# Two stages of a six-stage decoder rearranged: the state space stage on eight PSUM banks, and routed heads with gathered expert matrices

## The edit

In the state space stage all eight PSUM banks become one table of uses. Two of the gate projections move ahead of the low-rank projections and two behind the first turn (a transpose of a batch's first block). The softplus is split into a series part and a closing part, the four groups get buffers of their own, ScalarE takes its exponentials and logarithms in runs, and the last group closes inside the scan loop. Of the next batch, two input projections and convolutions are issued before this batch's output projection, and its normalisation behind the third convolution. One piece of the broadcast rows (c_all 8 to 11), now used as a softplus buffer first, is loaded after the softplus. In the routed heads stage the block-diagonal matrices of all experts lie in device memory, and two indirect transfers fetch those chosen; the loop over batches is unrolled, with the next batch's dot products, logits and choice woven between the steps of this one, six PSUM banks instead of four, and a semaphore for each expert's routing weights.

```diff
-        e_sp, ln_sp, ser_sp = [work[:, 0:2, :], work[:, 6:8, :]], work[:, 2:4, :], work[:, 4:6, :]
+        e_sp = [work[:, 2 * g:2 * g + 2, :] for g in range(4)]
+        ln_sp = [more[:, 0:2, :], c_all[:, 8:10, :]]
+        ser_sp = [scaled_sb[:, 1, :, :, :].rearrange("p i t n -> p i (t n)"), more[:, 2:4, :]]
...
-        proj = s.ps("proj", [P, 2, BANK])
-        dbx_ps = s.ps("dbx", [P, 2, 2 * BANK])
-        y_ps = s.ps("y", [P, 2, BANK])
+        proj = s.ps("proj", [P, 8, BANK])
+        dbx_ps = proj[:, 2:6, :].rearrange("p (a i) n -> p a (i n)", a=2)
+        y_ps = proj[:, 6:8, :]
...
+        first = [("in", 0), ("in", 1)]
+        rest = ([("in", m) for m in range(2, NBLK)] + [("gate", 0), ("gate", 1), ("x", 0), ("dt", 0), ("dt", 1), ("bc", 0), ("dt", 2), ("bT", 0)]
+                + [("dt", m) for m in range(3, NBLK)] + [("gate", m) for m in range(2, 6)] + [("turn", 0), ("gate", 6), ("gate", 7)]
+                + [("turn", m) for m in range(1, NBLK)])
+        uses = [(0,) + use for use in first]
+        for b in range(BATCH):
+            uses += [(b,) + use for use in rest]
+            uses += [(b + 1,) + use for use in first] if b + 1 < BATCH else []
+            uses += [(b, "out", t) for t in range(TB)]
+        place = {use: j for j, use in enumerate(uses)}
+        banks = {"in": (0, 1, 5, 7, 6, 2, 3, 4), "x": (5,), "dt": (7, 6, 3, 0, 1, 5, 7, 6), "bc": (2,), "bT": (4,), "gate": (0, 1, 2, 3, 4, 5, 6, 7),
+                 "turn": (0, 1) * (NBLK // 2), "out": (6, 2, 3, 4)}
...
+                sp.wait_ge(dt_ready, NBLK // 2 * (b + 1))
+                rows(c_all[:, 8:12, :], NSTATE + 8, 4, c_in[2])
...
+                if blk == 0 and j < 2:
+                    taken(pe, (b, "gate", 3 if j == 0 else 5))
...
+            def gates(b, ms):
+                pe.wait_ge(gate_half, 16 * b + 16)
+                for m in ms:
+                    project(b, "gate", m, NBLK + m)
+
...
             for b in range(BATCH):
-                pe.wait_ge(x_in, 16 * b + 16)
-                for m in range(NBLK):
+                for m in range(2, NBLK):
                     project(b, "in", m, m)
+                gates(b, (0, 1))
...
-                pe.wait_ge(gate_half, 16 * b + 16)
-                for m in range(NBLK):
-                    project(b, "gate", m, NBLK + m)
+                gates(b, range(2, 6))
                 turn(NBLK * b)
-                start = NBLK * DUOS * b
+                gates(b, (6, 7))
...
+                        if g == end - 1 and b + 1 < BATCH:
+                            pe.wait_ge(x_in, 16 * (b + 1) + 16)
+                            project(b + 1, "in", 0, 0)
                         sums(g - 1)
-                sums(start + NBLK * DUOS - 1)
+                sums(end - 1)
+                if b + 1 < BATCH:
+                    project(b + 1, "in", 1, 1)
                 for t in range(TB):
+                    if t == 0:
+                        pe.wait_ge(y_done, NBLK * b + NBLK - 1)
                     out = bank(b, "out", t)
-                    if t == 0:
-                        pe.wait_ge(y_done, NBLK * b + NBLK)
                     for k in range(NBLK):
+                        if t == 0 and k == NBLK - 1:
+                            pe.wait_ge(y_done, NBLK * b + NBLK)
                         mm = pe.matmul(out, gate[:, k, t * P:(t + 1) * P], w_out_sb[:, k, :],
                                        start=(k == 0), stop=(k == NBLK - 1))
...
+                biased(3)
+                for g in range(1, NBLK // 2):
+                    exponential(g)
+                    for m in (2 * g + 2, 2 * g + 3):
+                        if m < NBLK:
+                            biased(m)
+                for g in range(1, NBLK // 2):
+                    logarithm(g)
+                for m in range(2, 6):
+                    gated(b, m)
...
-                act.wait_ge(dt_ready, NBLK // 2 * (b + 1))
+                gated(b, 6)
...
+                    if g < start + 4:
+                        act.wait_ge(dt_ready, NBLK // 2 * b + g - start + 1)
...
+                    if g == start + 1:
+                        act.wait_ge(dt_ready, NBLK // 2 * b + 3)
...
+                if b + 1 < BATCH:
+                    smooth(b + 1, 0)
+                    smooth(b + 1, 1)
...
+            def series(b, g):
+                e, ser = e_sp[g], ser_sp[g % 2]
+                dve.wait_ge(exp_done, NBLK // 2 * b + g + 1)
+                link(dve.tensor_scalar(ser, e, -1 / 4, 1 / 3, ALU.mult, ALU.add))
+                link(dve.tensor_tensor(ser, ser, e, ALU.mult))
+                link(dve.scalar_tensor_tensor(out=ser, in0=ser, scalar=-1 / 2, in1=e,
+                                              op0=ALU.add, op1=ALU.mult))
+                link(dve.scalar_tensor_tensor(out=ser, in0=ser, scalar=1.0, in1=e,
+                                              op0=ALU.add, op1=ALU.mult))
+
...
+            conv(0, 0)
+            conv(0, 1)
+            for b in range(BATCH):
+                for m in range(2, NBLK):
+                    conv(b, m)
+                    if m == 2 and b:
+                        norm(b - 1)
+                series(b, 0)
+                softplus(b, 0)
+                dve.wait_ge(dt_ready, NBLK // 2 * b + 1)
+                dt_u(NBLK * b)
+                series(b, 1)
+                series(b, 2)
+                softplus(b, 1)
+                softplus(b, 2)
+                series(b, 3)
+                start, end = NBLK * DUOS * b, NBLK * DUOS * (b + 1)
+                dve.wait_ge(proj_full, at(b, "gate", NBLK - 1) + 1)
+                for g in range(start, end):
+                    blk, j, n = parts(g)[1:]
+                    if g == start + 2:
+                        softplus(b, 3)
+                    scan(g)
+                    if j == 2 and blk:
+                        finish(n - 1)
+                finish(NBLK * b + NBLK - 1)
+                if b + 1 < BATCH:
+                    conv(b + 1, 0)
+                    conv(b + 1, 1)
+                dve.wait_ge(res_in, 16 * b + 16)
...
+            sp.dma_start(rows[0][:, :, :], x_in[0]).then_inc(x_loaded[0], 16)
+            sp.dma_start(route_sb[:, 0, :], w_route[:, 0, :]).then_inc(route_in[0], 16)
+            sp.dma_start(b_route_sb[:, :], b_route.partition_broadcast(P)).then_inc(small_in, 16)
+            sp.dma_start(lane_sb[:, :], lane).then_inc(small_in, 16)
+            for e in range(1, EXPERTS):
+                sp.dma_start(route_sb[:, e, :], w_route[:, e, :]).then_inc(route_in[e], 16)
+            sp.dma_start(rows[1][:, :, :], x_in[1]).then_inc(x_loaded[1], 16)
+            sp.dma_start(w3_sb[:, :, :], w3).then_inc(w3_in, 16)
+            sp.dma_start(b3_sb[:, :], b3.partition_broadcast(P)).then_inc(small_in, 16)
+            for b in range(2, BATCH):
+                sp.dma_start(rows[b][:, :, :], x_in[b]).then_inc(x_loaded[b], 16)
...
+            turn(0)
+            sum_up(0)
+            for b in range(BATCH):
+                pe.wait_ge(picked[b % 2], 16 * TOP * (b // 2 + 1))
+                taken(pe, "xT", b, TB - 1)
+                ups(b, 0)
+                for g in range(KD):
+                    if g + 1 < KD:
+                        ups(b, g + 1)
+                    if g == 0:
+                        pe.wait_ge(gated, TOP * (b + 1))
+                    out = bank("down", b, g)
+                    for k in range(TOP):
+                        taken(pe, "up", b, TOP * g + k)
+                        mm = pe.matmul(out, pick[:, b % 2, k, P + 1:2 * P + 1], hid[:, TOP * (g % 2) + k, :], start=(k == 0), stop=(k == TOP - 1))
+                    mm.then_inc(full, 1)
+                pe.wait_ge(w3_in, 16)
+                for t in range(TB):
+                    out = bank("out", b, t)
+                    taken(pe, "down", b, KD - 1)
+                    for k in range(KD):
+                        mm = pe.matmul(out, yT[:, k, t * P:(t + 1) * P], w3_sb[:, k, :], start=(k == 0), stop=(k == KD - 1))
+                        if (t, k) == SUM_AFTER and b + 1 < BATCH:
+                            sum_up(b + 1)
+                    mm.then_inc(full, 1)
+                if b + 1 < BATCH:
+                    turn(b + 1)
...
+            for b in range(BATCH):
+                pool.wait_ge(row_ready, b + 1)
+                if b >= 2:
+                    pool.wait_ge(full, uses.index(("down", b - 2, KD - 1)) + 1)
+                for k in range(TOP):
+                    pool.indirect_dma_start(pick[:, b % 2, k, :], None, picks, bass.IndirectOffsetOnAxis(ap=row[:, k:k + 1], axis=0),
+                                            bounds_check=EXPERTS * P - 1).then_inc(picked[b % 2], 16)
...
+            def dot(b, e):
+                if e == 0:
+                    dve.wait_ge(x_loaded[b], 16)
+                    if b >= 2:
+                        dve.wait_ge(sums_full, b - 1)
+                if b == 0:
+                    dve.wait_ge(route_in[e], 16)
```

(213 more changed lines are left out.)

338 lines of the change are left out of this document (90 added, 248 removed).

## What the kernel has to compute

```python
_L0_attn_ref (state space; I = 1024 inner channels, N = 16 states, R = 128):
    proj = einsum('blh,ph->blp', x, in_proj_w);  h_in, gate = split(proj, 2)
    u = silu(causal_conv_4_taps(h_in, conv_w) + conv_b)
    ssm = einsum('bli,pi->blp', u, x_proj_w);  ts, Bm, Cm = split(ssm, [R, R + N])
    dt = softplus(einsum('blr,ir->bli', ts, dt_proj_w) + dt_proj_b)
    dA = exp(dt[..., None] * -exp(A_log));  dBx = (dt * u)[..., None] * Bm[:, :, None, :]
    h = scan along l of h[l] = dA[l] * h[l - 1] + dBx[l]
    y = einsum('blin,bln->bli', h, Cm) + D * u
    return einsum('bli,hi->blh', y * silu(gate), out_proj_w)

_L1_ffn_ref (routed heads; 8 experts, 2 chosen for a whole batch, 16 heads of 32):
    logits = x.reshape(b, -1) @ switch_w.T + switch_b
    gate, top_idx = top_k(softmax(logits), 2)
    h = gelu(einsum('bhsd,bkfd->bkhsf', xh, w1[top_idx]) + b1[top_idx])
    o = einsum('bkhsf,bkdf->bkhsd', h, w2[top_idx]) + b2[top_idx]
    return (x + (o * gate).sum(over k)) @ w3.T + b3

x is (4, 512, 512); six stages, each x = layernorm(x + stage(x)):
state space, latent attention, experts, linear attention, causal attention, routed heads
```

## Where the time went without the edit

| | before |
|---|---|
| median of 3 runs, us | 4689.99 (4688.23 to 4692.52) |
| time of the profiled execution, us | 4688.69 |
| its span in the profile, us | 4686.9 |
| mean granted TensorE clock, share of full speed | 0.95 |
| busy share: PE, DVE, ACT, POOL | 90%, 51%, 41%, 30% |
| state space: scan loops of batches 0 and 1 end; first scans of batch 1 | 295.5 us and about 615 us; 425.2 us |
| routed heads: first instruction | 4390.9 us |
| routed heads, batch 0: eighth dot product ends, first expert matmul | 4425.1 us, 4440.6 us |

### Its profile

The page is one execution under the profiler, slowest core; times in us unless marked ns, Lnnn a source line. Parts: engine busy times, 40 slices in busy tenths (PEclk is TensorE's granted clock), DMA queues, the critical chain, the costliest instruction groups (busy, mean ns, idle before and its releaser), DMA issues. The chain is left out here.

```text
span 4686.9 us, 43707 instructions
## 1 busy us (share of the span) xinstructions
PE 4213.8 (90%) x15383; PEld 2130.0 (45%) x15383; DVE 2396.9 (51%) x3386; ACT 1921.9 (41%) x4143; POOL 1392.4 (30%) x750
## 2 busy tenths in 40 slices
PE   7998999999979999999999999985996997999445
PEld 3654645636534444444444444443653443444222
DVE  5866857757634444444444444442001253666565
ACT  5947939839523333333333333331221111555211
POOL 1843826808622222222222222220332100000000
PEclk9999999999989999999999999996998998999777
DMA  3001001010031111111110111106333201000200
GB/s 120 1 36 46 1 37 45 12 62 1 10 120 44 44 39 33 55 33 33 33 55 33 33 37 42 33 17 249 59 67 97 97 18 75 1 30 10 120 36 18
DMA packets 57472, 226.49 MB, mean 48 GB/s; under 512 B 8176, under 2 KB 9968, under 8 KB 44976
## 3 DMA queue, kind: packets, MB, share of 16 engines
q1 hardware_dynamic: 47088, 202.84, 12.0%
q0 software_dynamic: 8736, 20.45, 2.4%
q10 hardware_dynamic: 1440, 0.45, 0.0%
HBM read 179.15 MB, written 44.56 MB: 48 GB/s over the span
## 5 line engine op out<-in xcount | busy, mean ns | idle before, releaser
L914 POOL TENSOR_TENSOR lat_prob<-lat_prob,lat_inv 128x1024 f32<-128x1024 f32 x256 | 479.5, 1894 | 1345.3 <-DVE lat_inv L950 1345.3
L853 ACT ACTIVATE lat_prob<-lat_score,lat_nmax 128x1024 f32<-128x1024 f32 x256 | 285.3, 1115 | 449.1 <-DVE lat_nmax L945 448.9
L463 DVE TENSOR_TENSOR_SCAN ssm_w_in<-ssm_work,ssm_dbx 128x512 f32<-128x512 f32 x342 | 398.4, 1208 | 110.5 <-issue 85.2
L763 PE MATMUL lat_proj<-lat_probT,lat_kv 128*128 128x512 f32 x1024 | 453.0, 595 | 0.0
L427 POOL TENSOR_TENSOR ssm_w_in<-ssm_w_in,ssm_c_all 128x1024 f32<-128x1024 f32 x171 | 404.5, 2366 | 156.0 <-DVE ssm_w_in L463 154.0
L956 DVE COPY lat_probT<-lat_turned 128x512 f32<-128x512 f32 x256 | 176.8, 691 | 466.2 <-PE lat_turned L799 466.2
L380 ACT ACTIVATE ssm_scaled<-ssm_dtuT,ssm_bT 128x128 f32<-128x128 f32 x1280 | 389.9, 389 | 24.6 <-PE ssm_dbx L256 24.5
L945 DVE TENSOR_REDUCE lat_nmax<-lat_score 128x1 f32<-128x1024 f32 x256 | 301.5, 1219 | 137.0 <-PE lat_score L787 137.0
L393 ACT ACTIVATE ssm_work<-ssm_dt,ssm_a 128x512 f32<-128x512 f32 x512 | 332.3, 711 | 7.9 <-DVE ssm_w_in L463 5.1
L266 PE MATMUL ssm_y<-ssm_w_in,ssm_id 128*128 128x512 f32 x684 | 321.1, 593 | 0.0
L799 PEld LDWEIGHTS lat_turned<-lat_id,lat_prob 128*128 128x128 f32 x2048 | 239.1, 142 | 168.9 <-issue 87.8
(11 more groups left out here) (312 smaller groups left out, 6423.9 us busy)
## 6 DMA issues: line engine op xcount, KB each, us to landing
lat_w_query<-in_lat_query SPq DMA_DIRECT2D x32, 512.0 KB, 3.3
lat_w_rank<-in_lat_rank SPq DMA_DIRECT2D x32, 448.0 KB, 3.2
ssm_c_all<-bc_rows SPq DMA_DIRECT2D x12, 1024.0 KB, 6.7
lat_w_wide<-in_lat_wide SPq DMA_DIRECT2D x32, 384.0 KB, 3.0
lat_fold_o<-folds SPq DMA_DIRECT2D x24, 512.0 KB, 3.6
moe_up_w<-in_moe_up SPq DMA_DIRECT2D x8, 1408.0 KB, 20.2
ssm_w_in<-in_ssm_in SPq DMA_DIRECT2D x5, 2048.0 KB, 7.7
rou_route<-in_route SPq DMA_DIRECT2D x8, 1024.0 KB, 13.7
```

The lines of the kernel that those rows point to most:

```text
L463: dve.tensor_tensor_scan(h[g % RING][:, i, :], decay[g % RING][:, i, :], source, 0.0, ALU.mult, ALU.add).then_inc(h_ready, 1)
L763: mm = pe.matmul(out, kv[:, b % 2, k, :], probT[:, h, k, :], start=(k == 0), stop=(k == KT - 1))
L853: act.activation(prob[:, q % 2, h, :], score[:, h, :, :].rearrange("p a n -> p (a n)"), ACT.Exp, bias=nmax[:, q, h:h + 1], accum_out=total ...
L914: pool.tensor_tensor(prob[:, q % 2, h, :], prob[:, q % 2, h, :], inv[:, q, h:h + 1].broadcast_to([P, CTX]), ALU.mult).then_inc(scaled, 1)
```

## Measured

New time over old: 0.9722, so faster.

| | before | after |
|---|---|---|
| median, us | 4689.11 (4 runs, 4686.17 to 4692.52) | 4558.18 (4 runs, 4554.46 to 4565.16) |
| ratio to before | | 0.9722, 95% interval 0.9705 to 0.9739 |
| span in the profile, us | 4686.9 | 4558.9 |
| state space, to the first issue of the next stage, us | 1292.5 | 1264.8 |
| the four stages between, us | 3098.4 | 3100.7 |

The change saves 130.9 us of the median and 128.0 us of the span: 102.7 us in the routed heads, 27.7 us in the state space stage, and the stages between, which the change does not touch, took 2.3 us more.

A forecast was written before the change was run, and what follows sets the result against it. The prediction took both stages to wait on chains across engines, not on one busy engine. From 4690 us it subtracted 96 us for the routed heads and 44 us for the state space, giving 4550 us, range 4520 to 4590.

The forecast's parts named there:

- Routed heads, forecast 96 us: Routed heads stage: dot products beside matmuls and gathers instead of building save three periods by 25 us, plus 21 us: 96 us.
- periods of about 40 us: Routed heads: a batch's period falls from about 65.5 us to about 40 us, counted as three periods saved by 25 us.
- the two ends: Routed heads: 21 us saved at the stage's two ends, including batch 0's last dot product ending 6 us earlier.
- State space, forecast 44 us: State space stage: three batch borders give 12 us each and the first prelude 8 us, 44 us in all.
- forecast 14: State space borders: early gate and input projections and fewer ScalarE table loads bring the first scan about 14 us earlier.
- forecast 8: State space, batch 0: the first prelude becomes 8 us shorter.
- the last 40 us ahead of the first scan: State space border before the change: softplus fills the last 40 of 89.5 us from the next convolution to the first scan.
- what the scan loop gives back: State space scan loop: softplus group moved into it and late broadcast rows give back 2 us at each border.
- The strongest case for slower: Scan loop late by 0.6 us in each of 256 steps, giving back 154 us: about 4704 us; chance of slower 0.02.

## Looking back

### Why the prediction was right, and where a term was off

- **The main cause of the gain.** Of 128.0 us of the span 102.7 us come from the routed heads, and most of that from weaving: the next batch's eight dot products (about 18 us of VectorE) lie beside this batch's matmuls. With the weaving alone undone (dot products, logits and choice of a batch behind the normalisation of the one before) the stage took 261.2 us instead of 193.4 us; with the gathers alone undone, so that VectorE built the matrices again, 230.0 us; before, 296.1 us. So the weaving is worth 67.8 us beside the gathers, and the gathers 36.6 us beside the weaving. Without the gathers 66.1 us of the gain stay, without the weaving 34.9 us, so the two add up and hardly touch each other. The semaphore for each expert's weights and the two more PSUM banks were in both runs and were not measured by themselves.
- **Routed heads, forecast 96 us, measured 102.7 us.** The forecast took each of the four batches for 65.5 us, a quarter of the 262 us from the first batch's last dot product to the end, and expected periods of about 40 us (75 us saved) and 21 us less at the two ends. The total was right and its division was not. Before, the periods between the last dot products were 69.2, 68.7 and 68.5 us and the last batch had 55.3 us. After, the periods were 37.4, 34.6 and 39.8 us, so they saved 94.7 us and not 75 us, and the ends saved 8.0 us and not 21 us: 3.9 us up to the first batch's last dot product (forecast 6 us) and 4.1 us in the last batch. The mechanism, dot products beside matmuls and a gather in place of building, was right. The two sizes were off by 20 us and 13 us in opposite directions, and that they nearly cancelled is luck.
- **State space, forecast 44 us, measured 27.7 us.** Two steps came out at their size: at each border the first scan of the next batch came 13.5 us earlier behind the load of the residual rows (forecast 14), and in batch 0 it started at 99.7 us instead of 107.6 us (forecast 8). One reading was short: the forecast gave the softplus the last 40 us ahead of the first scan, but its first instruction on VectorE comes 45.7 us ahead of it in the kernel before.
- **The term that was mis-sized** is what the scan loop gives back. I allowed 2 us a batch for two things together, the closing part of the last softplus group moved into the loop and the broadcast rows loaded after the softplus, and nothing for batch 0. The loop became 5.9 us longer in batch 0 and 6.7, 6.3 and 6.3 us longer in the next three. With only the softplus part moved back ahead of the loop, a batch took 303.6 us instead of 310.3 us and the kernel 4536.7 us instead of 4558.2 us. With only the rows loaded early it took 4559.7 us: they cost nothing that can be told from no difference. The softplus part stands between the second and third pair of scans, where it takes 6.4 us, while GpSimd multiplies at the same time, instead of 3.3 us ahead of the loop. The third pair of scans starts 5.9 us later for it, ScalarE waits 5.6 us for it before it makes the fourth pair's decays, and GpSimd is idle for 3.4 us until the third pair is done. VectorE had been idle for 34 us of the loop's 185 us before the change, and none of the delay disappeared in that. Ahead of the loop it was idle for 2.95 us anyway. By the traces the 5.9 us at the third pair are VectorE's own time in the part; no run separates what ScalarE's wait adds behind it.
- **What balanced.** The loop cost about 19 us more than forecast (5.9, 6.7, 6.3 and 6.3 us, less the 6 us allowed), the first scans brought 1.5 us less, and the untouched stages took 2.3 us more. Against that the heads brought 6.7 us more and the end of the state space stage 4.2 us (from the last load of residual rows to the next stage 42.8 us instead of 47.0 us), for which I had counted nothing. So the span fell by 128.0 us and not by 140 us. The range held the time because terms of both signs were open, not because each term was exact.
- **The strongest case for slower** was a scan loop that is late in every one of its 256 steps, by softplus, rows and banks that are now tied to it, and gives back 154 us. It gave back 25 us, most of it at one place in each batch (5.9 of 7.0 us in the second). The banks shared with the gate projections did not add to it: with the softplus part moved back the loop was 184.7 us long, as before (185.1 us).

What the gain of 13.5 us ahead of the first scan is made of (early input projections, early gate projections, fewer changes of ScalarE's table) was not taken apart; the timelines only show that the first softplus instruction of batch 1 came 79.99 us behind the last scan instead of 83.99 us, and that the rest of the softplus took 36.2 us instead of 45.7 us up to the first scan.

### What to carry to other kernels

When a stage runs its batches one after another, first look for the work of the next batch that needs nothing from this one: weaving a batch's 18 us of dot products, its logits and its choice between the matmuls of the batch before saved 68 us over four batches and removed no instruction. A piece of work that is moved into a pipelined loop can cost its full time there, and that time can be longer than elsewhere: here 5.9 to 6.7 us a batch for a piece of 3.3 us, although its engine was idle for 34 us of the loop. Put it where its engine already waits, here in the 2.95 us ahead of the first scan. Do not take an engine's idle share as room before you have looked at what waits for the moved result. And divide a stage into batches by the distance between the same two events, not by an average over the stage: the last batch was 13 us shorter than the others.

### What the runs showed of the hardware

VectorE's instructions with two inputs in SBUF stretch while GpSimd multiplies. The same sum over 128x1024 took 1.23 us alone and 3.23 us beside it, and the predicated copy 1.35 us and 2.29 us. GpSimd's own multiplication took 3.41 us instead of 2.36 us. A tensor_scalar with one input took 1.96 us beside another multiplication of GpSimd, at 385.40 us, and 0.69 us alone. Timeline of GpSimd in the kernel after, start of batch 1's scan loop:

```profile
412.02 2.36 POOL L484 TENSOR_TENSOR ssm_w_in<-ssm_w_in,ssm_c_all 128x1024 f32<-128x1024 f32 x1 [25.22 <-DVE ssm_w_in L521]
414.33 1.72 POOL L489 TENSOR_TENSOR ssm_dtu<-ssm_dt,ssm_u 128x512 f32<-128x512 f32 x1
416.01 3.41 POOL L484 TENSOR_TENSOR ssm_w_in<-ssm_w_in,ssm_c_all 128x1024 f32<-128x1024 f32 x1
422.84 2.35 POOL L484 TENSOR_TENSOR ssm_more<-ssm_more,ssm_c_all 128x1024 f32<-128x1024 f32 x1 [3.41 <-DVE ssm_more L521]
```

Worked out from these lines and VectorE's, the two engines look as if they took turns. GpSimd's small multiplication ends at 416.05, VectorE's copy 1.2 us behind it (417.26), GpSimd's next multiplication 2.2 us behind that (419.42), and VectorE's sum 1.1 us behind that (420.52): each close to what it takes alone. That is an estimate from these four ends.

The Trainium skill states in "GPSIMD Engine Reference", Specifications, that GpSimd's SBUF interfaces are shared with VectorE, with contention for VectorE instructions in a 2-port perf mode or with two SBUF inputs; the trace agrees, by the durations above. The scans, whose second input lies in PSUM, kept 2.33 us for two beside the same multiplications.

After the longer waits TensorE ran at the lower of its two clocks for a part of the next stretch. The stretches after gathers in the kernel after, the stretch of the matmuls first and its granted clock in the column behind the engines (0.60 and 0.53 are mixes of the levels of 1.2 and 2.4 GHz):

```profile
4406.20:4412.10 5.90, 5.88 (x8) 2.57 (x9) 0.64 (x3) 3.20 (x4) 4.92 (x4) 0.60 0.00 0
...
4443.10:4446.70 3.60, 3.54 (x9) 1.65 (x10) 3.51 (x4) 2.35 (x3) 3.05 (x2) 1.00 0.00 0
...
4479.90:4486.50 6.60, 6.60 (x9) 2.75 (x10) 3.92 (x5) 3.23 (x4) 6.01 (x4) 0.53 0.00 0
```

The same eight records took 3.7 us behind a wait of 0.9 us, 6.8 us behind one of 3.7 us and 5.4 us behind one of 3.2 us. So a wait that is 2.8 us longer costs, by estimate, about 6 us at that border, and this is about the difference between the two periods (34.6 us and 39.8 us). Their work differs in one thing: from the second border on the batch before is normalised and stored there. Its store of 1 MB was issued at 4474.80 us, between the two gathers of 4473.54 and 4475.20 us, which were in use 7.1 us behind the choice of the experts instead of 4.8 us at the border without a store. No run takes the store away, so that it delays the gather is not shown. The Trainium skill says in "TensorE: Matmul & The Clock Gate", What's actually happening, that an idle TensorE is clocked at 1.2 GHz and a busy one at 2.4 GHz; the three stretches after the gathers agree.
